# Neighbourhood attention with an MLP: the copies that lay out the keys' windows go from ScalarE to VectorE

**Profiler page.** The page is one execution under the profiler, slowest core; times in us unless marked ns, Lnnn a source line. Parts: engine busy times, 40 slices in busy tenths (PEclk is TensorE's granted clock), DMA queues, the critical chain, the costliest instruction groups (busy, mean ns, idle before and its releaser), DMA issues.

```text
span 4226.5 us, 123614 instructions
## 1 busy us (share of the span) xinstructions
PE 4022.6 (95%) x47688; PEld 2518.8 (60%) x47688; DVE 3637.2 (86%) x6174; ACT 3630.9 (86%) x5377; POOL 3636.9 (86%) x4092
## 2 busy tenths in 40 slices
PE   5899999999999999999999999999999999999997
PEld 3566556655666656566666666666656666656664
DVE  5888888888889888888888898888888888888884
ACT  4888888888888888889888888888888888988884
POOL 2788888888889888889988898898888898888885
PEclk8999999999999999999999999999999999999998
DMA  4555555555555555555555555555555555555551
GB/s 120 134 145 148 139 145 146 144 143 143 145 147 147 143 146 139 146 144 147 148 144 147 147 142 151 143 145 148 141 147 147 144 147 145 147 146 142 149 133 55
DMA packets 511562, 598.83 MB, mean 142 GB/s; under 512 B 76799, under 2 KB 409601, under 8 KB 508417
## 3 DMA queue, kind: packets, MB, share of 16 engines
q1 hardware_dynamic: 510976, 590.93, 53.1%
HBM read 197.30 MB, written 135.40 MB: 79 GB/s over the span
## 4 chain that ended last, share of the span: by engine, by line
PE 46%; SPq 18%; DMA 14%; POOL 9%; issue 7%; ACT 4%; DVE 2%; POOLq 0%; ACTq 0%; DVEq 0%
PE ps L368 46%; SPq L325 14%; DMA v_win<-v_rows 8%; DMA v_rows<-v_nat 6%; POOL p_lo L1065 3%; POOL g_lo L1091 2%; SPq L306 2%; DVE v_nat L766 1%; SPq L292 1%; POOL g_hi L1089 1%; POOL a_lo L1073 1%; ACT ln_s L920 1%; POOL a_hi L1071 1%; ACT p_hi L981 1%; ACT v_nat L966 1%
## 5 line engine op out<-in xcount | busy, mean ns | idle before, releaser
L1065 POOL TENSOR_TENSOR p_lo<-prob,p_hi 100x512 f16<-100x512 f32 x1024 | 1322.2, 1301 | 392.7 <-ACT p_hi L981 391.8
L980 ACT ACTIVATE prob<-ps 100x512 f32<-100x512 f32 x1024 | 613.3, 599 | 269.0 <-PE ps L368 267.6
L368 PEld LDWEIGHTS ps<-v_win,p_hi 100*128 100x128 f16 x8192 | 464.6, 98 | 396.9 <-DMA v_win<-v_rows 185.6
L368 PE MATMUL ps<-v_win,p_hi 100*128 100x65 f16 x8192 | 516.8, 194 | 150.3 <-DMA v_win<-v_rows 114.3
L1091 POOL TENSOR_TENSOR g_lo<-g,g_hi 128x512 f16<-128x512 f32 x512 | 600.8, 1173 | 41.0
L807 DVE TENSOR_TENSOR o_norm<-ps,recip 64x128 f32<-64x128 f32 x2048 | 591.3, 289 | 49.4
L981 ACT ACTIVATE p_hi<-ps 100x512 f16<-100x512 f32 x1024 | 617.0, 603 | 0.0
L791 DVE TENSOR_REDUCE maxima<-ps 128x8 bf16<-128x800 f32 x512 | 507.9, 992 | 50.2 <-PE ps L368 35.5
L706 DVE TENSOR_TENSOR ln_u<-ln_u,ln_s 128x1024 f32<-128x1024 f32 x256 | 367.5, 1435 | 162.5 <-ACT ln_s L911 158.7
L368 PE MATMUL ps<-v_win,p_lo 100*128 100x65 f16 x4096 | 481.9, 193 | 0.0
L988 ACT ACTIVATE g<-ps,b 128x512 f32<-128x512 f32 x512 | 338.5, 686 | 147.7 <-PE ps L368 146.2
(11 more groups left out here) (91 smaller groups left out, 10844.2 us busy)
## 6 DMA issues: line engine op xcount, KB each, us to landing
keys<-k_win SPq DMA_DIRECT2D x1536, 100.0 KB, 2.4
v_win<-v_rows SPq DMA_DIRECT2D x1024, 101.6 KB
queries<-q_nat SPq DMA_DIRECT2D x1536, 64.0 KB
v_rows<-v_nat SPq DMA_DIRECT2D x256, 260.0 KB, 4.5
xT<-in_x_dram SPq DMA_DIRECT2D x128, 512.0 KB, 4.0
out_dram<-y SPq DMA_DIRECT2D x256, 256.0 KB, 3.2
queries<-in_query_mask_dram SPq DMA_DIRECT2D x128, 160.0 KB
keys<-in_mlp_w_dram SPq DMA_DIRECT2D x2, 512.0 KB, 7.6
```

The lines of the kernel that those rows point to most:

```text
L368: return pe.matmul(o, a, b, start=start, stop=stop, skip_group_check=True)
L980: act.activation(prob[b][0:NK], ps[0:NK, B_ST + b, :], ACT.Exp, scale=INV * INV).then_inc(prob_ready, 1)
L1065: pool.tensor_tensor(p_lo[b][0:NK], prob[b][0:NK], p_hi[b][0:NK], ALU.subtract).then_inc(p_lo_ready, 1)
```

**Starting point.**

| | before |
|---|---|
| median of 3 runs | 4216.26 us |
| profiled execution, its own time | 4228.25 us |
| its span | 4226.5 us |
| PE busy | 4022.6 us (95%) |
| DVE busy | 3637.2 us (86%) |
| ACT busy | 3630.9 us (86%) |
| POOL busy | 3636.9 us (86%) |
| chain that ended last | PE 46%; SPq 18%; DMA 14%; POOL 9%; issue 7%; ACT 4%; DVE 2% |

**Computes.**

```python
def _arsinh_norm(x, w, b):
    return w * jnp.arcsinh(x) + b

def _na2d(x, qkv_w, qkv_b, proj_w, proj_b, num_heads=8, k=3):
    B, H, W, C = x.shape                                  # 16, 64, 64, 256, float32
    hd = C // num_heads                                   # 32
    q, kk, v = jnp.split(x @ qkv_w + qkv_b, 3, axis=-1)
    q = q.reshape(B, H, W, num_heads, hd) * hd ** (-0.5)
    ...
    nb_k = kk[:, ri, ci].reshape(B, H, W, k * k, num_heads, hd)   # 3x3 neighbours, clipped at the edge
    nb_v = v[:, ri, ci].reshape(B, H, W, k * k, num_heads, hd)
    attn = softmax(jnp.einsum('bijnd,bijmnd->bijnm', q, nb_k))
    out = jnp.einsum('bijnm,bijmnd->bijnd', attn, nb_v).reshape(B, H, W, C)
    return out @ proj_w + proj_b

h1 = _arsinh_norm(h, n1_w, n1_b)
h = h + _na2d(h1, qkv_w, qkv_b, proj_w, proj_b)
h2 = _arsinh_norm(h, n2_w, n2_b)
ff = gelu(h2 @ mlp_w1 + mlp_b1, approximate=False) @ mlp_w2 + mlp_b2
return h + ff
```

**Patch.** The function `windows_main` is moved from ScalarE's program to VectorE's; its waits, its addresses and its signal stay. Its call for the high parts (`lo` = 0) now stands at the end of quarter 1, and that for the low parts at the end of quarter 3. On ScalarE both stood in quarter 3, between `root` and `log2_`. In the opening, both calls follow `q_low`.

```diff
             # VectorE's program
+            def windows_main(t, par, lo):
+
+                if lo == 0:
+                    v.wait_ge(k_hi_ready, signals(t, G, G))
+                    v.wait_ge(k_in[par], landed(t - 2, K_DMAS))
+                else:
+                    v.wait_ge(k_lo_ready, signals(t, G, G))
+                for g in range(G):
+                    a = k_nat[:, lo, g]
+                    rows = bass.AP(a.tensor, a.offset, [list(a.ap[0]), [TS, TILES], [PITCH, TS], [1, WIN]])
+                    to = k_win[par][:, lo, g].rearrange("p c (r j) -> p c r j", j=WIN)
+                    s = v.tensor_copy(to[:, :, 1:1 + TS], rows)
+                if lo == 1:
+                    s.then_inc(win_main, 1)
...
                     if att:
                         sum_reciprocal(t, 2 * k + 1)
                         normalise(t, 2 * k + 1)
+                    if k == 1 and pre:
+                        windows_main(t + 2, par, 0)
+                    if k == 3 and pre:
+                        windows_main(t + 2, par, 1)
...
             # ScalarE's program
-            def windows_main(t, par, lo):
...
-                    s = act.activation(to[:, :, 1:1 + TS], rows, ACT.Copy)
...
                     if k == 3 and post:
                         root(ln2_s[:], ln2a, root2, t - 1)
-                    if k == 3 and pre:
-                        windows_main(t + 2, par, 0)
-                        windows_main(t + 2, par, 1)
                     if k == 3 and post:
                         log2_(t - 1)
```

More of the change, by code:

```diff
@@ L833, in opening @@
                     q_low(t + 2, t % 2, 1)
+                    windows_main(t + 2, t % 2, 0)
+                    windows_main(t + 2, t % 2, 1)
                 if t == -1:
@@ L944, in k_high @@
                                ACT.Identity, bias=bqk[:, G + g:G + g + 1]).then_inc(k_hi_ready, 1)
-            def windows_main(t, par, lo):
[L948 to L956, removed]
-                    s = act.activation(to[:, :, 1:1 + TS], rows, ACT.Copy)
-                if lo == 1:
-                    s.then_inc(win_main, 1)
             def v_high(t, n):
@@ L1009, in opening @@
                     q_high(t + 2, t % 2, 1)
-                    windows_main(t + 2, t % 2, 0)
-                    windows_main(t + 2, t % 2, 1)
             def step(t, u):
```

**Predicted.** A loop of several engines was taken to set the pace; VectorE's 28.4 + 3.2 + 1 = 32.6 us a band against 32.0 made about 128 x 0.6 = 75 us more: 4290 us, range 4195 to 4400.

**Outcome.** The edit hardly moved the run time (-0.31%).

The changed kernel takes 4200.55 us (median of 8 runs, 4195.09 to 4206.56) against 4213.84 us before (8 runs, 4205.16 to 4223.81). The ratio is 0.9969, 95% interval 0.9956 to 0.9983: 0.3% faster, where 1.8% slower was forecast.

A forecast was written before the change was run, and what follows sets the result against it.

The forecast's parts named there:

- The pace is set by the loop through the low parts of V, their store and the gathers: Per band, waits through VectorE's low parts of V, their 4.26 us store and the gathers set the pace, not ScalarE.
- ScalarE's relief brings nothing: Last quarter: ScalarE loses 2.65 us of copies a band, but still waited 0.45 us for TensorE, so no gain counted.
- A copy costs VectorE 0.8 us, 3.2 us a band: Four copies on VectorE: about 0.43 us each alone, plus some of half a microsecond for busy GpSimd.
- About 1 us of waits is left, so the band grows to 32.6 us: VectorE's band: 28.4 us busy, 3.2 of copies, some 1 of waits, making 32.6 against 32.0.
- What delays the low parts of V delays the store and the gathers as much: High pair: half fits the 0.75 us idle ahead of the signs; the rest delays low parts of V, store and gathers.
- The way in which it would be faster: Copies of about 0.3 us fit VectorE's idle time, ScalarE answers TensorE sooner: about 4190 us; over 0.5% faster, chance 0.14.

**Why the prediction was wrong.**

**Main cause.** The time hardly moved because the copies left an engine that was waiting and filled waits of another, while what sets the pace stayed as it was. That is TensorE, busy about 31.1 us of each band (the ends of its instructions are modelled), which took 32.1 us before and 31.9 to 32.1 after, and the loop that makes it wait: the low parts of V, their store to DRAM, the gathers of the V windows behind it. VectorE's work went from 28.3 to 29.3 us a band and stayed below both. The idle time of VectorE ahead of its three groups with the largest falls went from 195.3 to 66.4 us (signs of the first norm 96.0 to 17.6, low parts of K 44.0 to 13.4, reciprocals 55.3 to 35.4). With each copy made twice, and VectorE busy 3825.4 us instead of 3637.2 before, the kernel was at 1.0016 of the time before (1.0001 to 1.003), against 0.9969 and 0.9978 with each made once. With the load of x issued after the V store, and no copy moved, it was at 0.9892 (0.9869 to 0.9914), and TensorE was busy the same 31.1 us of a band of 31.63.

**The pace is set by the loop through the low parts of V, their store and the gathers: right, but incomplete.** The queue issued the store 0.05 us after the low parts of V, in the mean over the bands. The kernel with the load of x moved behind the store waited 425.9 us for the store instead of 557.0, took 4169.59 us against 4213.59, and kept the part of the band from the gathers to the low parts of V at 20.0 us. The prediction left out that TensorE, busy 95% of the span, fills all but about 1 us of each band. As long as TensorE's own work stays, that 1 us bounds what the relief of another engine can bring.

**ScalarE's relief brings nothing: right, for a reason that was too small.** The reason given was that ScalarE waited 0.45 us for TensorE behind the copies, which alone cannot take up 2.65 us. With the four copies left out on ScalarE, but for one row, and not made on VectorE, the ratio was 1.0003 (0.9988 to 1.0018). ScalarE then waited 168.2 us for VectorE ahead of the log of the second norm, 1.3 us a band; before, with the copies in place, it had waited 4.2 us there. That wait was not foreseen.

**A copy costs VectorE 0.8 us, 3.2 us a band: wrong, and the first step that failed.** In a band at 2007 us of the trace, the high pair took 0.56 us and the low pair 1.07, together 1.63 us; all 512 copies took 212.8 us, 1.66 a band. The prediction took its size from additions of a bias on float32, which cost 1021 ns beside a busy GpSimd. It erred in both parts of that sum. The copy alone was estimated at 0.43 us, in proportion to a conversion of 1024 float32 columns (694 ns). Even for float32 that is low: 512 columns took 429 ns, which puts 640 at an estimated 0.50 us. From float16 to float16, which is what these copies are, two took 0.56 us together. The Trainium skill ("VectorE: DVE Perf Modes", "The perf-mode tier table") gives a bf16 tensor_copy within SBUF its fourfold rate, 693 ns for 2048 elements, and float32 the twofold one. By that page's split of the 693 ns into about 158 fixed cycles and the rest ("Side-by-side: where the cycles go for N=2048 bf16"), 640 elements of 16 bits are an estimated 0.33 us; the trace's copies have a minimum of 0.31 and a median of 0.37 us, which agrees. And the half microsecond for GpSimd was put on every copy, though it depends on what GpSimd does at that moment. The high pair lies in a gap that GpSimd has at the end of quarter 1, waiting for the probabilities (0.41 to 0.81 us in nine of ten bands). Only the low pair met one of GpSimd's low-part instructions for long, and the instruction behind it no longer did: the signs of the second norm went from 1669 to 1264 ns. The Trainium skill ("SBUF — State Buffer", "Terms") calls the port pair of the two engines exclusive, held for a full instruction, the loser blocked. That the first low copy of that band took 0.78 us, and ended 0.18 us after GpSimd's instruction did, agrees with it.

**About 1 us of waits is left, so the band grows to 32.6 us: wrong.** The net addition to VectorE was 124 us over the kernel, 0.97 us a band, against 3.7 us idle by the prediction's own count. The sum added a whole engine's work to a rest of waits that no row gave, and so made VectorE the limit, which no run showed it to be: a band of 32.0 us had room even for the 3.2 us, by 0.4 us. With the copies doubled VectorE was busy 91% of the span, 29.7 us a band, and the band was 32.09 us.

**What delays the low parts of V delays the store and the gathers as much: wrong in size, as far as the profiles show.** The store runs behind 512 KB of x. When the low parts came later, the store landed sooner: in the kernel with doubled copies the part of the band up to the low parts of V was 0.37 us longer than with single ones, and the way from the store's issue to the first gather 0.18 us shorter. That is one pair of profiles; against the repeat of the changed kernel (5.41 us) it is 0.45 us shorter.

**The way in which it would be faster:** the prediction named copies of about 0.3 us that fit into the idle time, and a time of about 4190 us. The high copies came to that, the low ones to 0.53, and they did fit. The other half, a ScalarE that answers sooner, did not come true: relief alone gave 1.0003. So that 4190 us lies near the 4200.55 measured is luck.

**What stays open.** The gain of 0.2 to 0.3% came out twice (0.9956 to 0.9983 and, repeated, 0.9966 to 0.999), but its source is only narrowed down. It is not ScalarE's relief by itself. VectorE's copies with ScalarE's kept gave 0.9994, the high pair alone on VectorE 0.9988 and the low pair alone 0.9991, none clear of 1. Part of the repeated gain may be TensorE's granted clock (1 is 2.4 GHz). Of the 31 runs of the kernel before that were made beside the repeat, nine at 0.989 took 4239.3 us in the mean and eight at 0.991 took 4233.1. The changed kernel's ten runs had 0.9907 in the mean against 0.9899, worth an estimated 3 of its 10 us. In three profiles without copies on VectorE the stretch from store to gather took 5.39 to 5.49 us, mean 5.43; in five with them 5.14 to 5.41, mean 5.29; the rest of the band averaged 26.73 and 26.72 us. That difference of 0.14 us, times 128 bands, is 18 us, somewhat more than the gain, but one of the five, the changed kernel itself repeated, had 5.41. The load of x ahead of the store landed in 4.0 us (median) in the three, in 4.0 and 3.9 with one pair on VectorE, in 3.7 in the three with all four copies there, and in 3.5 with the copies doubled. So it lands sooner the more VectorE copies, but two of those kernels were no faster (0.9994 and 1.0016), and why it should land sooner was not found.

**What to carry to other kernels.**

An engine's busy share plus the added work is not a forecast: find the engine with the least idle time per band (here TensorE, about 1 us) and the loop that makes it wait, and ask whether the added work lies in that loop and whether a wait later in it gives the delay back. Here, with the copies doubled, the low parts of V came 0.37 us later in the band, and 0.18 us of that seemed to come back while their store landed behind another load. Price a moved instruction by its own types and by what the neighbouring engine does in that very place, gap or not. And where the loop runs through a store and its landing, look first at what is issued ahead of the store: moving one 512 KB load behind it brought 1.1%, the change studied here 0.3%.

**What the runs showed of the hardware that was not expected.**

- The same float16 copy of 128x640 took 772 ns on ScalarE; on VectorE, where GpSimd was idle, two in a row took 0.56 us.
- VectorE and GpSimd delay each other by place. With the low copies on VectorE, GpSimd's row copies beside them went from 496 to 540 ns; with every copy doubled, GpSimd's low parts of the probabilities went from 1301 ns (before) to 1437 ns.
- The landing of a transfer went with its distance from the one ahead in the queue: 6.06 us from the V store's issue to the first gather at 0.5 to 1 us behind the x load, 5.14 us at 1.5 to 2 us.
- The load of x landed in 4.0 us with the window copies on ScalarE, in 3.7 with them on VectorE and in 3.5 with them doubled there. No run shows why.
